# One of two bank-freeing additions moved behind a reciprocal in the attention stage

## The chip, the core and the metric

One core of a Trainium2 chip runs the kernel. The metric is the time of one execution in microseconds (us) on the device, and of a kernel the median of its runs is taken. Engines are named as in the profile: PE is TensorE (PEld its weight loads), DVE is VectorE, ACT is ScalarE, POOL is GpSimd, SP is SyncE.

## The reference

A two-layer audio tower over 64 sequences of 23 tokens (1472 tokens, width 512): a tokenizer projection, a gated power attention, a mixture of 16 experts, a second attention, and a quantized feed-forward. The change lies in the first attention alone:

```python
q = (hidden_states @ Wq).reshape(B, T, H * R, D)      # H = 8 heads of keys, R = 2 query heads each, D = 128
k = (hidden_states @ Wk).reshape(B, T, H, D)
v = (hidden_states @ Wv).reshape(B, T, H, D)
...
qk = jnp.einsum('bthd,bshd->bhts', q, k) * scale
a = qk ** DEG                                         # DEG = 2
a = jnp.where(causal, a * jnp.exp(gate), 0.0)
norm = jnp.sum(a, axis=-1) + 1e-06
y = jnp.einsum('bhts,bshd->bthd', a, v)
y = y / jnp.transpose(norm, (0, 2, 1))[..., None]
...
return y @ Wc + bc
```

## The kernel before, in words

The first attention is a loop over eight heads `i`; each head works through four chunks `c` of 368 tokens (16 sequences of 23). `g = 4 * i + c` counts the chunks. Every engine has its own program of this loop, in an order written out by hand, and the engines meet at semaphores. A matmul of full precision is made of three f16 matmuls (L935 to L937, high by high, low by high, high by low).

**PE, one chunk** (`head`, L1009 to L1060). It projects the chunk (queries, keys, values: `head_project`, 12 matmuls each), multiplies queries by keys (L1022), turns the values (L1028), and then comes to the part at issue. Where `c` is 1, 2 or 3 it runs `out_proj` for the chunk before, blocks 0 and 1, then the matmul that sums the weights (L1038, released by `b_a`, it raises `b_sm`), then blocks 2 and 3 of `out_proj`, and then waits for the normalized weights (`b_a` again) and multiplies them by the values (L1049, 32 groups of small matmuls). After it comes a piece of the next projection. In chunk 0 there is no `out_proj`; projections stand at those places.

**`out_proj` and its banks** (L989 to L998). A block is 6 matmuls that write PSUM bank 6 or 7 (`6 + blk % 2`), so blocks 1 and 3 share bank 7. Before each block PE waits until the sum that last lay in that bank has been taken out:

```python
pe.wait_ge(b_acc, free(4 * g + blk))
```

`free(n)` is `n + 1` and `b_acc` starts at 2, so block n waits for the addition number n - 2: block 2 waits for the addition of block 0, block 3 for the addition of block 1. The addition is `accumulate` on DVE (L1574 to L1580): it waits for its block (`b_wc`), adds the bank into `big` and raises `b_acc`.

**DVE, one chunk** (L1590 to L1626). It prepares the gates, makes the raw weights `a` (L1605, raises `b_a`), then, where `c` is not 0, adds blocks 0 and 1. Then it waits for the sum of weights (`b_sm`), takes its reciprocal (L1611), and multiplies the weights by it (L1612, raises `b_a`). After that come, in chunk 0, the low half of the output weights (`unit_b_lo`); in chunk 3 the low half of the next head's weights (`unit_a_lo`, L1405, for which PE waits with its next projection, `pe.wait_ge(wa_lo, i + 2)`); then the additions of blocks 2 and 3; in chunks 1 and 3 two thirds of an expert's low half (`expert_lo`, L1405); and the low half of the attention's output (L1624, raises `b_lo`, for which the later `out_proj` waits). Behind chunk 3 the head ends with all four additions of chunk 3.

**ACT** takes the projections out of PSUM (L680, L682), makes the exponentials and squares (L697, L699), the high halves of weights, and the high half of the output (L719) once L1049 is done. **SP and POOL** load and store weights for the experts and the next head.

Of the kernel before, what the change touches and what calls it, by code (L numbers as in the profile page):

```python
# [147 lines left out]
def build(nc, t, out):  # L148
    ctx = ExitStack()
    with ctx:  # L150
# [107 lines left out]
        def windows(y, x):  # L258

            return y[:].rearrange("p r t -> p (r t)").rearrange("p (n q s) -> p q n s", q=4, s=SL)[:, 2 * x:2 * x + 2]  # L260

        def weighted(x):

            return ps[:, 2 + 2 * x:4 + 2 * x, 0:REP * AT].rearrange("p q (n s) -> p q n s", s=SL)
# [1121 lines left out]
        def _(dve):  # L1386
# [20 lines left out]
            def unit_a_lo(n):  # L1407
                dve.wait_ge(wa_hi, n + 1)
                split_lo(wa[1][:].rearrange("p a b -> p (a b)"), st_a[:], wa[0][:].rearrange("p a b -> p (a b)"), wa_lo)

            def unit_b_lo(n):
                dve.wait_ge(wb_hi, n + 1)
                split_lo(wb[1][:].rearrange("p a b -> p (a b)"), st_b[:], wb[0][:].rearrange("p a b -> p (a b)"), wb_lo)
# [160 lines left out]
            def accumulate(g, c, blks=range(4)):  # L1574

                for blk in blks:
                    dve.wait_ge(b_wc, 4 * g + blk + 2)
                    acc = big[:, blk, c * CW:(c + 1) * CW]
                    V.scalar_tensor_tensor(acc, ps[:, 6 + blk % 2, 0:CW], 1.0 / (WS * AS), acc, ALU.mult,  # L1579
                                           ALU.add).then_inc(b_acc, 1)  # L1580

            def expert_lo(e, x):
                if x == 0:
                    dve.wait_ge(es_hi, e + 1)
                cols = slice(x * 1024, (x + 1) * 1024)
                split_lo(B["we_sp"][:, EW + x * 1024:EW + (x + 1) * 1024], B["we_st"][:, cols], B["we_sp"][:, cols], es_lo)

            with dve.Fori(0, HEADS) as i:
                order.enter(i, 1 + CH * 2 + 1)
                order(V.tensor_copy(B["LGh"][:], B["LG"][:, ds(i, 1), :].rearrange("p a b -> p (a b)")))  # L1590
                for c in range(CH):
                    g = CH * i + c
                    if c == 0:
                        dve.wait_ge(gr_in, 64 * (i + 1))
                        dve.sem_inc(passed, 1)
                    order(V.tensor_tensor(B["gt"][:], B["gr"][:, 4 * c:4 * c + 4, :],
                                          B["LGh"][:, 4 * c:4 * c + 4].unsqueeze(2).broadcast_to([P, 4, SL]), ALU.subtract))
                    if c == CH - 1:
                        dve.sem_inc(b_gr, 1)
                    V.tensor_tensor(B["gt"][:], B["gt"][:], mask[:].unsqueeze(1).broadcast_to([P, 4, SL]),  # L1600
                                    ALU.add).then_inc(b_g, 1)
                    dve.wait_ge(b_E, g + 1)
                    dve.wait_ge(b_sq, g + 1)

                    V.scalar_tensor_tensor(B["a"][:], B["sq"][:], eps_row[:, 0:1], B["E"][:].unsqueeze(1).broadcast_to([P, REP, AT]),  # L1605
                                           ALU.add, ALU.mult).then_inc(b_a, 1)
                    if c:
                        accumulate(g - 1, c - 1, (0, 1))
                    dve.wait_ge(b_sm, g + 1)
                    dve.sem_inc(passed, 1)  # L1610
                    order(V.reciprocal(B["rs"][:].rearrange("p r x -> p (r x)"), ps[:, 3, REP * AT:2 * REP * AT]))  # L1611
                    V.tensor_tensor(B["a"][:], B["a"][:], B["rs"][:], ALU.mult).then_inc(b_a, 1)  # L1612
                    if c == 0:
                        unit_b_lo(i)
                    if c == CH - 1:
                        unit_a_lo(i + 1)
                    if c:
                        accumulate(g - 1, c - 1, (2, 3))
                    if c % 2:
                        expert_lo(2 * i + c // 2, 0)  # L1620
                        expert_lo(2 * i + c // 2, 1)
                    for x in range(2):
                        dve.wait_ge(b_hi, 2 * g + x + 1)
                        V.tensor_tensor(windows(B["yT_lo"], x), weighted(x), windows(B["yT_hi"], x), ALU.subtract).then_inc(b_lo, 1)  # L1624
                    if c % 2:
                        expert_lo(2 * i + c // 2, 2)  # L1626
                dve.wait_ge(q_abs, 3 * i + 4)
                order(V.tensor_tensor(asum[:], asum[:], apart[:], ALU.add))
                dve.sem_inc(q_sum, 1)
                accumulate(g, c)  # L1630
                order.leave(HEADS)
# [535 lines left out]
```

## Time and profile before

| | |
|---|---|
| runs | 1394.37, 1400.38, 1400.41 us; median 1400.38 us |
| profiled execution, its own time | 1394.37 us |
| its span | 1392.6 us |
| first attention in it | from about 146 to 609 us |
| granted PE clock, whole span | 0.937 of full speed |
| PE, DVE, ACT busy | 88%, 62%, 44% |

The span is the part of the execution that the profile covers; 1.8 us of the profiled execution's time lie around it. A granted clock of 1.0 is 2.4 GHz, 0.5 is 1.2 GHz.

### The profile page before, as it was taken

How to read it: one execution, taken by the hardware profiler on the slowest of the kernel's cores; microseconds unless marked ns; L12 is line 12 of the kernel's file. 1: busy time of each engine (PE TensorE's matmuls, PEld its weight loads, DVE VectorE, ACT ScalarE, POOL GpSimd, SP SyncE). 2: the span in 40 equal slices, each digit the busy share in tenths (PEclk: the TensorE clock that was granted, in tenths of full speed). 3: DMA queues.
4: the chain of work that ended last, by engine and by line, in shares of the span. 5: the costliest groups of instructions: out<-in, count | busy, mean ns of one | idle time of the engine just before them, and what ended most of it. 6: DMA issues, size and time to landing. Idle time of an engine off the chain costs nothing.

```text
span 1392.6 us, 30551 instructions
## 1 busy us (share of the span) xinstructions
PE 1228.8 (88%) x10764; PEld 716.6 (51%) x10778; DVE 864.4 (62%) x1767; ACT 612.8 (44%) x1054; POOL 230.3 (17%) x280
## 2 busy tenths in 40 slices
PE   5999899999999999957799999999957885959997
PEld 2446566666666666635344444444524564424443
DVE  5995454655546555488844554454367677778886
ACT  3444444544445444425244444444432332246664
POOL 2220000000000000000123333233268500110000
PEclk9998999999999999985899999999977887989998
DMA  5121352444524445215147767775247600000000
GB/s 196 61 83 49 144 212 109 181 170 161 205 109 181 169 164 203 107 46 185 41 149 252 268 217 280 263 252 184 92 144 128 102 2 2 1 1 16 23 23 27
DMA packets 43277, 180.98 MB, mean 130 GB/s; under 512 B 9172, under 2 KB 10512, under 8 KB 35408
## 3 DMA queue, kind: packets, MB, share of 16 engines
q0 software_dynamic: 19744, 95.41, 20.7%
q1 hardware_dynamic: 20016, 72.15, 14.5%
q10 hardware_dynamic: 3456, 12.58, 2.6%
q8 instruction: 41, 0.67, 0.2%
q14 instruction: 20, 0.16, 0.0%
HBM read 132.39 MB, written 47.73 MB: 129 GB/s over the span
## 4 chain that ended last, share of the span: by engine, by line
PE 53%; DVE 24%; issue 12%; ACT 4%; POOL 3%; DVEq 2%; DMA 1%; another core or an unknown queue 0%; ACTq 0%; SPq 0%; POOLq 0%
PE ps L935 14%; PE ps L937 14%; PE ps L936 14%; DVE rs L1611 2%; PE ps L1049 2%; POOL h L539 2%; DVE ff L2043 2%; DVE amf L2050 2%; PE ps L1028 1%; PE ps L1123 1%; PE ps L1376 1%; DVE we_sp L1405 1%; DVE bst L1478 1%; ACT vp L682 1%; PE ps L1358 1%
## 5 line engine op out<-in xcount | busy, mean ns | idle before, releaser
L935 PE MATMUL ps<-nT_hi,wa_hi 128*128 128x368 f16 x576 | 190.4, 331 | 10.7 <-DVE wa_lo L1405 7.7
L936 PE MATMUL ps<-nT_lo,wa_hi 128*128 128x368 f16 x576 | 189.8, 330 | 0.0
L937 PE MATMUL ps<-nT_hi,wa_lo 128*128 128x368 f16 x576 | 189.1, 328 | 0.0
L1772 DVE SCALAR_TENSOR_TENSOR nrm<-ps,xg,nrm 128x256 f32<-128x256 f32 x61 | 29.5, 484 | 122.9 <-ACT nrm L749 102.0
L523 POOL DMA_INDIRECT xg<-xrow,idx x61 | 61.2, 1003 | 264.1 <-PE ps L1123 104.2
L935 PE MATMUL ps<-wide,xT 128*128 x244 | 92.8, 380 | 13.5 <-issue 8.0
L1605 DVE SCALAR_TENSOR_TENSOR a<-sq,eps_row,E 128x184 f32<-128x184 f32 x32 | 13.1, 409 | 131.3 <-ACT sq L699 131.3
L1579 DVE SCALAR_TENSOR_TENSOR wide<-ps,wide 128x368 f32<-128x368 f32 x128 | 66.8, 537 | 42.1 <-PE ps L937 42.1
L937 PE MATMUL ps<-wide,xT 128*128 x244 | 92.5, 379 | 0.0
L936 PE MATMUL ps<-wide,xT 128*128 x244 | 92.5, 379 | 0.0
L1358 PE MATMUL ps<-qw,qT 128*128 128x512 bf16 x372 | 85.7, 383 | 4.0 <-DVE ff L2043 2.6
L935 PE MATMUL ps<-yT_hi,wb_hi 128*128 128x368 f16 x256 | 82.9, 324 | 5.9 <-DVE yT_lo L1624 5.1
L936 PE MATMUL ps<-yT_lo,wb_hi 128*128 128x368 f16 x256 | 82.7, 323 | 0.0
L937 PE MATMUL ps<-yT_hi,wb_lo 128*128 128x368 f16 x256 | 82.6, 323 | 0.0
L935 PEld LDWEIGHTS ps<-nT_hi,wa_hi 128*128 128x128 f16 x576 | 58.0, 101 | 47.1 <-issue 17.0
L937 PEld LDWEIGHTS ps<-nT_hi,wa_lo 128*128 128x128 f16 x576 | 58.1, 101 | 36.8 <-issue 5.3
L936 PEld LDWEIGHTS ps<-nT_lo,wa_hi 128*128 128x128 f16 x576 | 57.9, 101 | 33.6 <-issue 4.4
L502 POOL TENSOR_TENSOR rt_out<-rt_in,neg_half 128x1 f32<-128x1 f32 (+3 forms) x54 | 33.1, 613 | 236.9 <-DVE rt_in L1417 236.9
L518 POOL DMA_DIRECT2D wsp<-we_sp x16 | 8.6, 539 | 384.5 <-DVE we_sp L1405 384.5
L751 ACT ACTIVATE hh<-nrm 128x256 f16<-128x256 f32 x73 | 30.4, 416 | 94.0 <-DVE nrm L1772 91.7
L740 ACT ACTIVATE xT<-ps 128x1024 f16<-128x1024 f16 x61 | 62.3, 1023 | 17.2 <-PE ps L1123 10.3
L744 ACT ACTIVATE hT<-ps 128x512 f16<-128x512 f16 x73 | 43.5, 596 | 49.0 <-PE ps L1140 45.6
(317 smaller groups left out, 2884.0 us busy)
## 6 DMA issues: line engine op xcount, KB each, us to landing
we_st<-in_we POOLq DMA_DIRECT2D x16, 1536.0 KB, 6.8
wsp<-we_sp POOLq DMA_DIRECT2D x16, 1536.0 KB, 5.4
wide<-wsp SPq DMA_DIRECT2D x16, 1536.0 KB
yslot<-yt POOLq DMA_DIRECT2D x61, 256.0 KB
wq_st<-in_ffq SPq DMA_DIRECT2D x24, 512.0 KB, 4.4
wq_st<-in_ffq ACTq DMA_DIRECT2D x24, 512.0 KB
wide<-in_wa SPq DMA_DIRECT2D x10, 1024.0 KB, 6.6
xt<-in_x SPq DMA_DIRECT2D x12, 512.0 KB, 3.5
```

Of the source, the lines that this page charges most:

```text
L502: nc.gpsimd.tensor_tensor(dst, src, neg_half[:, 0:src.shape[1]], ALU.pow).then_inc(done, 1)
L523: pool.indirect_dma_start(Q["xg"][:, g % 4, :].bitcast(U32), None, xrow, bass.IndirectOffsetOnAxis(ap=idx[:, g:g + 1], axis=0)).then_inc(x ...
L539: pool.indirect_dma_start(h[:, k, :], None, yslot, bass.IndirectOffsetOnAxis(ap=slot[:, k, j:j + 1], axis=0), compute_op=ALU.add).then_inc ...
L740: nc.scalar.activation(Q["xT"][:, p].rearrange("p a b -> p (a b)"), ps[:, p, :].bitcast(F16), ACT.Copy).then_inc(m_xe, 1)
L744: nc.scalar.activation(Q["hT"][:, p].rearrange("p a b -> p (a b)"), ps[:, 4 + p, 0:256].bitcast(F16), ACT.Copy).then_inc(m_he, 1)
L751: nc.scalar.activation(Q["hh"][:, p, 0, :], ht, ACT.Copy).then_inc(m_hi, 1)
L935: nc.tensor.matmul(dst, lhs[0], rhs[0], start=start, stop=False)
L936: nc.tensor.matmul(dst, lhs[0], rhs[1], start=False, stop=False)
L937: return nc.tensor.matmul(dst, lhs[1], rhs[0], start=False, stop=stop)
L1358: ins = nc.tensor.matmul(ps[:, 2 * (f % 2) + q, :], Gm["qT"][:, b, ds(k * P, P)], qw[:, q, b * FF + f * 512:b * FF + (f + 1) * 512], start ...
L1579: V.scalar_tensor_tensor(acc, ps[:, 6 + blk % 2, 0:CW], 1.0 / (WS * AS), acc, ALU.mult, ALU.add).then_inc(b_acc, 1)
L1772: V.scalar_tensor_tensor(ht, ps[:, 2 + p, FI:2 * FI], AS / WS if x is None else xgw[:, x, ds(D + e, 1)], sgt[:, p, :], ALU.mult, ALU.mult) ...
```

## The change

In chunks 1, 2 and 3 the addition of block 1 moves on DVE from ahead of the wait for the sum of weights to behind the multiply by the reciprocal. The addition of block 0 stays. In chunk 3 the moved addition stands ahead of `unit_a_lo`, and in all three it stands ahead of the additions of blocks 2 and 3. Nothing is added or removed on any engine, and the programs of PE, ACT, SP and POOL are as before.

```diff
                     if c:
-                        accumulate(g - 1, c - 1, (0, 1))
+                        accumulate(g - 1, c - 1, (0,))
                     dve.wait_ge(b_sm, g + 1)
                     dve.sem_inc(passed, 1)
                     order(V.reciprocal(B["rs"][:].rearrange("p r x -> p (r x)"), ps[:, 3, REP * AT:2 * REP * AT]))
                     V.tensor_tensor(B["a"][:], B["a"][:], B["rs"][:], ALU.mult).then_inc(b_a, 1)
-                    if c == 0:
+                    if c:
+                        accumulate(g - 1, c - 1, (1,))
+                    else:
                         unit_b_lo(i)
                     if c == CH - 1:
                         unit_a_lo(i + 1)
```

## Rows read from the trace of the kernel before

**Rows 1.** The page: busy time of each engine, share of the span, instructions.

```profile
PE 1228.8 (88%) x10764; PEld 716.6 (51%) x10778; DVE 864.4 (62%) x1767; ACT 612.8 (44%) x1054; POOL 230.3 (17%) x280
```

**Rows 2.** Busy time by stretch, one head each: the second, seventh and eighth.

```profile
203.90:261.80 57.90, 55.73 (x570) 36.13 (x569) 31.99 (x54) 27.19 (x48) 2.15 (x4) 1.00 0.43 165
...
493.40:551.30 57.90, 55.96 (x533) 36.11 (x533) 31.99 (x54) 26.54 (x45) 2.15 (x4) 0.97 0.43 165
551.30:609.20 57.90, 51.37 (x528) 33.13 (x526) 31.32 (x51) 25.10 (x44) 1.61 (x3) 0.94 0.31 119
```

**Rows 3.** Waits, 150 to 612 us: waiter, releaser, total, times, longest.

```profile
DVE a L1605 <- ACT sq L699: 130.6, 31, 6.5
...
PE ps L935 <- DVE wa_lo L1405: 7.7, 7, 1.1
...
PE ps L935 <- DVE yT_lo L1624: 5.1, 1, 5.1
```

**Rows 4.** Timeline of PE, third head, chunk 3: start, duration.

```profile
302.35 0.35 PEld L1038 LDWEIGHTS ps<-a,blk 128*128 128x128 f32 x2
...
303.75 0.32 PE L935 MATMUL ps<-yT_hi,wb_hi 128*128 128x368 f16 x1
...
304.53 0.32 PE L937 MATMUL ps<-yT_hi,wb_lo 128*128 128x368 f16 x1
...
304.99 1.10 PE L1049 MATMUL ps<-a,v 32*128 32x46 f32 x32
...
307.19 0.33 PE L935 MATMUL ps<-nT_hi,wa_hi 128*128 128x368 f16 x1 [1.10 <-DVE wa_lo L1405]
```

**Rows 5.** Timeline of DVE, the same chunk.

```profile
302.70 0.54 DVE L1579 SCALAR_TENSOR_TENSOR wide<-ps,wide 128x368 f32<-128x368 f32 x1 [0.39 <-PE ps L937]
303.16 1.30 DVE L1611 RECIPROCAL rs<-ps 128x184 f32<-128x184 f32 x1
304.49 0.35 DVE L1612 TENSOR_TENSOR a<-a,rs 128x184 f32<-128x184 f32 x1
304.76 2.28 DVE L1405 SCALAR_TENSOR_TENSOR wa_lo<-wide,wa_hi 128x2048 f16<-128x2048 f32 x1
...
310.13 0.98 DVE L1624 TENSOR_TENSOR yT_lo<-ps,yT_hi 128x368 f16<-128x368 f32 x2
```

**Rows 6.** Chunk 0 of that head: weight load of L1038, and the reciprocal.

```profile
263.79 0.35 PEld L1038 LDWEIGHTS ps<-a,blk 128*128 128x128 f32 x2
...
264.57 1.31 DVE L1611 RECIPROCAL rs<-ps 128x184 f32<-128x184 f32 x1 [2.13 <-PE ps L1038]
```

**Rows 7.** Timeline, end of that head: an addition and the block it releases.

```profile
312.55 0.54 DVE L1579 SCALAR_TENSOR_TENSOR wide<-ps,wide 128x368 f32<-128x368 f32 x1 [0.23 <-PE ps L937]
...
313.14 0.33 PE L935 MATMUL ps<-yT_hi,wb_hi 128*128 128x368 f16 x1
```

**Rows 8.** Timeline of DVE, chunk 2 of that head, where no weights follow.

```profile
290.39 0.35 DVE L1612 TENSOR_TENSOR a<-a,rs 128x184 f32<-128x184 f32 x1
290.65 0.98 DVE L1579 SCALAR_TENSOR_TENSOR wide<-ps,wide 128x368 f32<-128x368 f32 x2
292.57 0.99 DVE L1624 TENSOR_TENSOR yT_lo<-ps,yT_hi 128x368 f16<-128x368 f32 x2 [0.93 <-ACT yT_hi L719]
```

**Rows 9.** Reciprocals, third and seventh head: chunk 3 and the next chunk 0.

```profile
322.49 1.31 DVE L1611 RECIPROCAL rs<-ps 128x184 f32<-128x184 f32 x1 [2.14 <-PE ps L1038]
...
534.84 1.30 DVE L1611 RECIPROCAL rs<-ps 128x184 f32<-128x184 f32 x1
555.50 1.31 DVE L1611 RECIPROCAL rs<-ps 128x184 f32<-128x184 f32 x1 [2.14 <-PE ps L1038]
```

**Rows 10.** Stretches around the seventh and behind the eighth head's chunk 3; columns as in 2.

```profile
535.00:540.00 5.00, 3.76 (x46) 2.33 (x45) 4.97 (x6) 4.98 (x6) 0.00 (x0) 0.89 0.62 202
540.00:545.00 5.00, 5.00 (x26) 2.82 (x25) 3.99 (x6) 1.60 (x3) 0.54 (x1) 0.77 0.79 323
...
602.00:604.00 2.00, 1.90 (x7) 0.98 (x8) 1.25 (x3) 0.00 (x0) 0.53 (x1) 0.50 0.04 8
```

## The prediction

> **What bounds the kernel now.** I read the page first: PE is busy 88% of the span, DVE 62%, ACT 44% [rows 1]. That is an average over stages with different limits, so I then took the table of stretches, cut at the heads of the first attention: in a steady head PE works 55.7 of 57.9 us while DVE works 32.0 [rows 2]. The list of waits for this stage says the same from the other side: DVE sits 130.6 us, more than 4 us a chunk, until ACT has squared what PE gave it, while PE waits for DVE seven times 1.1 us for the low half of the next head's weights (L1405), and once 5.1 us for L1624 at the very end [rows 3]. So PE sets the pace. Time that PE loses in a chunk is lost, unless it falls ahead of a wait that PE has anyway; time that DVE loses is mostly free, except between L1038 and L1049, where the two engines answer each other. Last I read that place in the timeline, on PE [rows 4] and on DVE [rows 5].
>
> There, in chunk 3 of the third head, DVE adds block 1 at 302.70, takes the reciprocal at 303.16, multiplies at 304.49, and PE's L1049 starts at 304.99. PE meanwhile does blocks 2 and 3 of `out_proj`, block 3 from 303.75 with its last matmul at 304.53. Matmuls follow each other by 0.156 us ((304.53 - 303.75) / 5), so a block is 0.94 us, block 3 ends at 304.69, and PE then idles 0.30 us for the normalized weights.
>
> **What the move can give.** The reciprocal stands right behind the addition of block 1: 303.16 - 302.70 = 0.46 us on DVE's queue. But it also needs the sum of L1038. Chunk 0 shows when that alone would let it go: 264.57 - 263.79 = 0.78 us after L1038's weight load begins [rows 6]. In chunk 3 the load begins at 302.35 [rows 4], so the sum releases the reciprocal at 303.13 whatever DVE does. The move gives 0.03 us, not 0.46. The addition was hidden behind L1038.
>
> **What the move takes.** Block 3 writes the bank that block 1 filled, and PE doesn't start it before the addition of block 1. Before, that addition ended at 303.24 (302.70 + 0.54), ahead of block 3's 303.75, so the wait cost nothing. Now it comes behind the multiply. DVE: reciprocal 303.13, multiply 1.33 later at 304.46 (304.49 - 303.16), the addition 0.27 later at 304.73 (304.76 - 304.49) [rows 5]; chunk 2 shows 0.26 for the same succession to an addition [rows 8]. From the start of an addition to the block that it releases are 313.14 - 312.55 = 0.59 us [rows 7]. Block 3 therefore starts at 305.32 instead of 303.75: PE idles 1.57 us. It ends 0.94 later, at 306.26; L1049, whose weights have long been ready, follows at once: 306.26 instead of 304.99. Each of the chunks 1 and 2 so costs 1.27 us of PE time (1.57 new, less the 0.30 idle that goes).
>
> Queued behind the held block on PE are L1049 and the next projection; ACT's L719 and then DVE's L1624 wait for L1049. In chunk 2, L1624 already waited 0.93 us for ACT [rows 8], so it only moves along with PE. Behind the addition of block 1 on DVE stand those of blocks 2 and 3, and block 3's can now start only some 1.2 us later; DVE's free 130.6 us take that up [rows 3]. That slack is a queue's, and doesn't help the held block.
>
> In chunk 3 part of it is covered. PE there waited until 307.19 for L1405, which started at 304.76 [rows 4, 5]. L1405 now starts behind the addition: 304.73 + 0.46 = 305.19, 0.43 later, and the projection at 307.62. L1049 runs from 306.26 for 1.10 us to 307.36, still ahead of that. So chunk 3 costs 0.43 us, not 1.27. L1624 at 310.13 is on DVE's unbroken queue and moves by the same 0.43. Chunk 0 is untouched.
>
> A head: 1.27 + 1.27 + 0.43 = 2.97 us; eight heads: **23.8 us**. The eighth has no next projection, but DVE's queue is the same there, and PE then waits for L1624, so 0.43 holds.
>
> In the Trainium skill, PSUM — Partial Sum Buffer, section Engine vs sequencer instructions, matmuls start and complete in program order, though weight loads may be pulled ahead. By that rule L1049 can't pass the held block; L1038's load in the rows above does lie ahead of its matmul's turn, but no row shows a matmul out of order. If one could pass, the sum would be near nothing.
>
> **The clock.** L1049 together with the 1.1 us wait behind it cost PE its clock in one head of seven: there the reciprocals of chunk 3 and the next chunk 0 are 555.50 - 534.84 = 20.66 us apart instead of 322.49 - 303.16 = 19.33, so 1.33 us were lost [rows 5, 9], and the granted clock was 0.89 and 0.77 [rows 10]. The change makes 24 gaps of 1.57 us, each followed by 0.94 us of dense matmuls and L1049. Bounds: no fall at any (0), and one at each, 24 x 1.33 = 32 us. The nearest rows are those seven gaps: at one in seven, 24 gaps give 3.4 falls, 4.6 us, less the one that exists, 3.3 us. Against it, in the eighth head PE waits 5.1 us for L1624 [rows 3], and the `out_proj` behind that wait begins at 0.50 of the clock [rows 10]; this gap gets 0.84 us shorter (1.27 - 0.43), and if the clock then holds, 24 matmuls save 0.156 us each, 3.7 us. I take +1.5 us for both.
>
> The Trainium skill, TensorE: Matmul & The Clock Gate, section HAM oscillation, warns that waits recurring in a matmul loop throttle the array again each time. By this rule every gap could cost; the rows bear it out once in seven.
>
> **Sum.** 23.8 + 1.5 = 25.3 us. On the profiled execution, 1394.4 us with its 1392.6 of span, that makes 1419.7. But this is the fastest of three runs; the others took 1400.4, 6.0 more, and the median is theirs. On the median: 1400.38 + 25.3 = 1425.7 us; I say **1425 us**, 1.8% slower.
>
> **Rivals.**
> *The clock falls at most gaps.* For it: L1049 plus a shorter wait did it once. Against: in the other six it did not, and dense work stands on both sides of the new gap. At two gaps in three, 16 x 1.33 = 21 more: 1446 us. 12%.
> *The stall is absorbed.* Needs PE slack behind L1049 in chunks 1 and 2; PE's free 2.2 us a head [rows 2] are 1.1 before the projection in chunk 3 and some 0.3 per chunk before L1049, both already in the sum. Time then 1400 us. 3%.
> *Faster.* Place: the reciprocal's start. If L1038's sum were really there early and the 0.46 us of the addition held up the reciprocal, PE could win back its 0.30 us idle, 24 x 0.30 = 7.2 us: 1393 us. It decides only if block 3 isn't held, so if the addition of block 1 reaches PE within 0.59 us of the reciprocal's start (303.75 - 303.16), and the reciprocal alone lasts 1.30. 2%.
> *Chunk 3 isn't covered,* or the handover costs more than 0.59: 8 x 0.84 = 7 more, 1432 us. 10%.
> The forecast itself: 73%.
>
> **How the numbers follow.** Low end: the profiled run's level with the 3.7 us of the last `out_proj` won and no new fall, 1394.4 + 23.8 - 3.7 = 1414. High end: the median's level, the uncovered chunk 3 and six falls (8), 1400.4 + 23.8 + 7 + 8 = 1439. Faster by over 0.5% (about 7 us, what a measurement of this kernel can tell from no change): 0.02; within: 0.03; slower: 0.95.
>
> **What the profile after would show.** Each head's period 57.9 plus 3.0 us. PE waiting 24 times for DVE L1579 ahead of block 3's first L935, about 1.57 us each. The reciprocal, now behind a wait for L1038 in all chunks, only 0.03 us earlier. The wait for L1405 down from 1.1 to about 0.26. The idle ahead of L1049 gone. I am wrong if block 3 starts before the addition of block 1, if DVE's chain from L1038 to that addition is shorter than 1.6 us, or if the granted clock of the stage leaves 0.99 by much.

## The result, and the profile after

The changed kernel takes 1433.8 us (median of four runs, 1432.5 to 1437.4) beside 1397.4 us: 36.4 us slower, ratio 1.0277, 95% interval 1.0219 to 1.0337. A fifth execution, the profiled one, took 1428.7 us with a span of 1426.5, against 1394.4 and 1392.6 before: 34.3 us more. It is the fastest of the five; its granted clock over the whole span is 0.934, and those of the other four are 0.927 to 0.931. What is read from the trace below holds for it alone.

The list of waits of the changed kernel, 146 to 640 us (waiter, releaser, total us, times, longest), shows who is late now:

```profile
DVE a L1605 <- ACT sq L699: 141.8, 32, 8.1
...
DVE rs L1611 <- PE ps L1038: 35.3, 32, 2.1
...
PE ps L935 <- DVE wide L1579: 33.9, 24, 1.4
```

The last row is new: 24 times, once in each of chunks 1 to 3 of the eight heads, PE waits 1.41 us for an addition, L1579, before an `out_proj` block. PE's 7 waits for L1405 [rows 3] are gone from the list, below what it shows. The reciprocal now waits for L1038 in all 32 chunks.

The timeline of PE in the changed kernel, third head, chunk 3 (start, duration), beside [rows 4]:

```profile
314.48 0.34 PEld L1038 LDWEIGHTS ps<-a,blk 128*128 128x128 f32 x2
...
315.73 0.32 PE L937 MATMUL ps<-yT_hi,wb_lo 128*128 128x368 f16 x1
...
317.46 0.33 PE L935 MATMUL ps<-yT_hi,wb_hi 128*128 128x368 f16 x1 [1.41 <-DVE wide L1579]
...
318.25 0.32 PE L937 MATMUL ps<-yT_hi,wb_lo 128*128 128x368 f16 x1
318.50 1.11 PE L1049 MATMUL ps<-a,v 32*128 32x46 f32 x32
...
319.75 0.33 PE L935 MATMUL ps<-nT_hi,wa_hi 128*128 128x368 f16 x1
```

And of DVE, beside [rows 5]:

```profile
315.26 1.31 DVE L1611 RECIPROCAL rs<-ps 128x184 f32<-128x184 f32 x1 [0.81 <-PE ps L1038]
...
316.60 0.35 DVE L1612 TENSOR_TENSOR a<-a,rs 128x184 f32<-128x184 f32 x1
316.87 0.53 DVE L1579 SCALAR_TENSOR_TENSOR wide<-ps,wide 128x368 f32<-128x368 f32 x1
317.32 2.28 DVE L1405 SCALAR_TENSOR_TENSOR wa_lo<-wide,wa_hi 128x2048 f16<-128x2048 f32 x1
```

Block 2 ends at 315.89 (its last matmul 315.73 + 0.16), block 3 starts at 317.46: 1.57 us. (The list counts 1.41 of them, from the end of the row, 315.73 + 0.32.) From the addition's start (316.87) to the block are 0.59 us. L1049 comes 4.02 us after L1038's weight load (318.50 - 314.48); before it was 2.64 (304.99 - 302.35 in [rows 4]): 1.38 us later. The reciprocal comes 0.78 us after that load (315.26 - 314.48); before it was 0.81 (303.16 - 302.35), so the addition ahead of it had held it for 0.03 us.

**Where the 34 us are.** The reciprocals make a clock of the chunks. Between them lie, in an undisturbed head:

| from, to | before | after | |
|---|---|---|---|
| chunk 0 to 1 | 10.38 | 10.34 | -0.04 |
| 1 to 2 | 14.11 | 15.48 | +1.37 |
| 2 to 3 | 14.11 | 15.48 | +1.37 |
| 3 to the next 0 | 19.33 | 19.77 | +0.44 |
| a head | 57.93 | 61.07 | +3.14 |

From the first reciprocal to the last the stage grew from 446.29 to 482.15 us, by 35.86. Eight times the first three rows and seven times the fourth are 24.7. The rest is the granted clock. Nine of the 24 gaps are followed by a slower stretch, in which the interval is 1.1 to 1.7 us longer than in the table: all three of the first and of the fourth head, that of chunk 1 in the sixth, those of chunks 2 and 3 in the seventh. DVE's reciprocals of the fourth head:

```profile
335.03 1.31 DVE L1611 RECIPROCAL rs<-ps 128x184 f32<-128x184 f32 x1 [2.13 <-PE ps L1038]
345.38 1.31 DVE L1611 RECIPROCAL rs<-ps 128x184 f32<-128x184 f32 x1 [0.82 <-PE ps L1038]
362.51 1.31 DVE L1611 RECIPROCAL rs<-ps 128x184 f32<-128x184 f32 x1 [0.81 <-PE ps L1038]
379.63 1.31 DVE L1611 RECIPROCAL rs<-ps 128x184 f32<-128x184 f32 x1 [0.81 <-PE ps L1038]
400.56 1.31 DVE L1611 RECIPROCAL rs<-ps 128x184 f32<-128x184 f32 x1 [2.13 <-PE ps L1038]
```

They are 17.13, 17.12 and 20.93 us apart, instead of 15.48, 15.48 and 19.77. The table of stretches around the second of these gaps, that of chunk 2 (length; busy us of PE, PEld, DVE, ACT, POOL; granted clock; DMA) and the timeline of PE say why:

```profile
364.00:366.00 2.00, 1.28 (x15) 0.75 (x18) 1.24 (x4) 0.00 (x0) 0.00 (x0) 1.00 0.53 221
366.00:368.00 2.00, 2.00 (x36) 1.32 (x33) 0.95 (x3) 0.86 (x2) 0.00 (x0) 0.68 0.00 0
368.00:370.00 2.00, 2.00 (x8) 1.05 (x7) 0.86 (x3) 0.00 (x0) 0.00 (x0) 0.50 0.01 1
370.00:372.00 2.00, 2.00 (x14) 1.19 (x13) 0.00 (x0) 0.48 (x1) 0.00 (x0) 0.97 0.06 17
```

```profile
364.71 0.33 PE L935 MATMUL ps<-yT_hi,wb_hi 128*128 128x368 f16 x1 [1.41 <-DVE wide L1579]
...
365.75 1.13 PE L1049 MATMUL ps<-a,v 32*128 32x46 f32 x32
...
368.02 0.51 PE L936 MATMUL ps<-nT_lo,wa_hi 128*128 128x368 f16 x1
368.32 0.51 PE L937 MATMUL ps<-nT_hi,wa_lo 128*128 128x368 f16 x1
```

After the gap and L1049 the clock is at 1.2 GHz (0.50); the projection's matmuls follow by 0.31 us instead of 0.156. Over the nine intervals that is 13.3 us. So: 24.7 + 13.3, less the 1.3 of the one such fall before [rows 9], less 0.9 because before's first interval was itself long (11.30 us against its usual 10.38): 35.8 of the measured 35.86. Behind the last reciprocal the changed kernel is 1.6 us shorter, and 0.4 ahead of the first, which leaves the 33.9 us between the two spans; its last `out_proj` still begins at 0.50, as before's [rows 10].

### The profile page after: what moved, and what is told of

It is laid out like the page before. It is cut to its first block, busy times and chain, and to the rows that moved or that the text cites. A ratio compares the mean times of both kernels' runs of the same rounds, so it can differ in the third digit from the quotient of the medians.

```text
span 1426.5 us, 30564 instructions
## 1 busy us (share of the span) xinstructions
PE 1241.8 (87%) x10777; PEld 717.1 (50%) x10778; DVE 866.0 (61%) x1767; ACT 614.0 (43%) x1054; POOL 230.9 (16%) x280
## 4 chain that ended last, share of the span: by engine, by line
PE 52%; DVE 25%; issue 12%; ACT 4%; POOL 3%; DVEq 2%; DMA 1%; another core or an unknown queue 0%; SPq 0%; ACTq 0%; POOLq 0%
PE ps L935 14%; PE ps L937 13%; PE ps L936 13%; DVE rs L1611 2%; PE ps L1049 2%; POOL h L539 2%; DVE ff L2045 2%; DVE amf L2052 2%; PE ps L1028 1%; DVE nrm L1774 1%; PE ps L1376 1%; PE ps L1358 1%; DVE bst L1478 1%; PE ps L1123 1%; ACT vp L682 1%
## 5 line engine op out<-in xcount | busy, mean ns | idle before, releaser
L935 PE MATMUL ps<-nT_hi,wa_hi 128*128 128x368 f16 x576 | 195.6, 340 | 3.9 <-DVE nT_lo L1442 3.0
L936 PE MATMUL ps<-nT_lo,wa_hi 128*128 128x368 f16 x576 | 194.4, 338 | 0.0
L937 PE MATMUL ps<-nT_hi,wa_lo 128*128 128x368 f16 x576 | 193.5, 336 | 0.0
L935 PE MATMUL ps<-yT_hi,wb_hi 128*128 128x368 f16 x256 | 83.1, 325 | 38.6 <-DVE wide L1579 33.9
L1579 DVE SCALAR_TENSOR_TENSOR wide<-ps,wide 128x368 f32<-128x368 f32 x128 | 66.8, 537 | 46.8 <-PE ps L937 46.8
L1358 PE MATMUL ps<-qw,qT 128*128 128x512 bf16 x384 | 88.8, 386 | 2.6 <-DVE ff L2045 2.6
L719 ACT ACTIVATE yT_hi<-ps 128x368 f16<-128x368 f32 x64 | 27.7, 486 | 88.5 <-PE ps L1049 88.5
```

What stands on the lines that cost most here:

```text
L935: nc.tensor.matmul(dst, lhs[0], rhs[0], start=start, stop=False)
L936: nc.tensor.matmul(dst, lhs[0], rhs[1], start=False, stop=False)
L937: return nc.tensor.matmul(dst, lhs[1], rhs[0], start=False, stop=stop)
L1358: ins = nc.tensor.matmul(ps[:, 2 * (f % 2) + q, :], Gm["qT"][:, b, ds(k * P, P)], qw[:, q, b * FF + f * 512:b * FF + (f + 1) * 512], start ...
```

## The experiments

Each is the changed kernel with the edit shown, unless said otherwise. "Before" was timed beside each group: 1396.2 us in the first (seven runs), 1395.5 in the second (23), 1393.3 in the last (14).

**own_bank: the bank taken away as a cause, DVE's order kept.**

```diff
-    pe.wait_ge(b_acc, free(4 * g + blk))
+    own = own3 and blk == 3                   # block 3 of the deferred out_proj
+    if own:
+        pe.wait_ge(b_ev, ready(5 * (g + 1) + 4))
+    else:
+        pe.wait_ge(b_acc, free(4 * g + blk))
...
-    ins = split3(ps[:, 6 + blk % 2, 0:CW],
+    ins = split3(ps[:, 1 if own else 6 + blk % 2, 0:CW],
...                                            # ahead of the next projection into bank 1
+    pe.wait_ge(b_acc, 4 * g - 2)
```

A second such wait, with `4 * g + 2`, stands behind chunk 3, and the addition of block 3 on DVE reads bank 1.

> The changed kernel, with its order on DVE, but block 3 of the deferred out_proj (chunks 1 to 3) writes bank 1, free at that time, instead of bank 7; it waits for ACT's copy of the turned values, long done, and the next projection into bank 1 waits for the addition. Theory A (the late addition of block 1 holds block 3 at its bank): the 1.4 to 1.6 us gaps ahead of block 3 go, L1049 comes as in the kernel before, chunk to chunk 14.1 us again in chunks 1 and 2; only the 0.43 us of chunk 3 stay (L1405 behind the addition), 8 x 0.43 = 3.4 us, so about 3 us above the kernel before. Rival B (DVE's new order itself is what costs, by its chain to L1049 or to L1624): it stays 30 us or more above the kernel before.

Measured 1399.0 us, ratio 1.0030 (1.0005 to 1.0055). Third head, chunk 2, timeline of PE (L1044 is L1038 there, L1055 is L1049), and the additions of blocks 1 to 3 on DVE (L1586 is L1579):

```profile
288.34 0.47 PE L1044 MATMUL ps<-a,blk 128*128 128x184 f32 x2
...
289.43 0.32 PE L937 MATMUL ps<-yT_hi,wb_lo 128*128 128x368 f16 x1
289.58 0.32 PE L935 MATMUL ps<-yT_hi,wb_hi 128*128 128x368 f16 x1
...
290.80 1.10 PE L1055 MATMUL ps<-a,v 32*128 32x46 f32 x32
```

```profile
290.57 1.43 DVE L1586 SCALAR_TENSOR_TENSOR wide<-ps,wide 128x368 f32<-128x368 f32 x3
```

Block 3 starts at 289.58 behind block 2 with no gap, though the addition of block 1 starts only at 290.57, and the intervals between reciprocals are 14.08, 14.09 and 19.78 us (one of the seven over chunk 3 is 21.12, by a fall of the clock). The late addition costs only through the bank; what DVE's order costs by itself is the 0.45 us of chunk 3 (19.78 against 19.33), whose wait for L1405 is in the list again (10.8 us in seven). Rival B fell.

**filled: the gap kept, PE busy in it.** The ten matmuls are extra work whose result is overwritten.

```diff
+    if fill and blk == 3:
+        for x in range(10):
+            nc.tensor.matmul(ps[:, 4, 0:CW], wb[0][:, 0, 0:P], B["yT_hi"][:, 0, :], start=True, stop=True)
     pe.wait_ge(b_acc, free(4 * g + blk))
```

> The changed kernel with ten throwaway matmuls of 368 columns (1.56 us, into a part of bank 4 that L1049 overwrites) ahead of the wait of block 3, so that PE works through the gap instead of idling. Theory A with the clock (25 us of gaps, and in the profiled execution nine stretches at 1.2 GHz, some 13 us): the gaps stay as long, the clock holds through the stage, periods are 15.5, 15.5, 19.8 and 10.3 us in every head, and the time is 8 to 13 us below the changed kernel. Rival C (the 13 us over the computed 25 are no matter of the clock but of something else that the gap delays): no gain, or slower by the extra matmuls.

Measured 1424.1 us, ratio 1.0199 (1.0162 to 1.0237): 10 us below the changed kernel. The two kernels were timed in different groups, and the intervals of their ratios overlap a little (1.0219 to 1.0237), so the reading rests on the trace. Its stretch from 146 to 580 us, that of the changed kernel, and that of before:

```profile
146.00:580.00 434.00, 427.31 (x4243) 274.86 (x4244) 229.62 (x385) 194.72 (x337) 15.07 (x28) 1.00 0.43 161
```

```profile
146.00:580.00 434.00, 398.82 (x3899) 251.76 (x3900) 223.55 (x373) 189.94 (x326) 14.55 (x27) 0.96 0.41 155
```

```profile
146.00:580.00 434.00, 417.91 (x4241) 270.86 (x4242) 238.64 (x404) 204.01 (x355) 15.62 (x29) 0.99 0.44 166
```

The granted clock is 1.00 against 0.96. Every interval is an undisturbed one (15.48 to 15.50, 19.78 or 19.79), and from first to last reciprocal it takes 469.00 us, 13.15 less than the changed kernel, which is its nine slow stretches (13.3) to within 0.2. Inside the stage ten added matmuls a gap cost nothing and kept the clock. Rival C fell. The two spans differ by only 6.0 us (1420.5 and 1426.5), as behind the last reciprocal this trace takes 803.8 us and the changed kernel's 796.9. The programs there are the same, and the traces of the other kernels of this case take 797 to 804; why is not shown. So what the stage gains is not read from one time of the whole kernel.

**both_late: the dose doubled.**

```diff
-    accumulate(g - 1, c - 1, (0,))            # ahead of the wait for the sum
+    pass
...
-    accumulate(g - 1, c - 1, (1,))            # behind the multiply
+    accumulate(g - 1, c - 1, (0, 1))
```

> The additions of both block 0 and block 1 behind the multiply in chunks 1 to 3. Theory A: block 2 is held now, from 302.8 to 305.3 in the times of the third head, and block 3 follows without a wait; L1049 comes at 307.3, 2.3 us later than before in chunks 1 and 2; chunk 3 about 1.25 us later; 5.85 us a head, 47 us, and with the clock's falls 60 us or more above the kernel before. Rival B (only the order of DVE's last addition ahead of the reciprocal matters): no more than the changed kernel's 36 us.

Measured 1449.3 us, ratio 1.0379 (1.0348 to 1.0410), 53 us above before. Timeline of PE, third head, chunk 2:

```profile
303.77 0.47 PE L1038 MATMUL ps<-a,blk 128*128 128x184 f32 x2
...
306.59 0.33 PE L935 MATMUL ps<-yT_hi,wb_hi 128*128 128x368 f16 x1 [2.35 <-DVE wide L1579]
...
308.57 1.10 PE L1049 MATMUL ps<-a,v 32*128 32x46 f32 x32
```

Block 2 is held now, and one gap of 2.5 us replaces that of 1.57. The intervals of chunks 1 and 2 are 16.42 us, 2.31 over before against 2.30 expected (16.49 and 16.50 in the eighth head). Rival B fell. Chunk 3 has 21.68, 2.35 over before and 1.1 over the expected 20.6, alike in the seven heads that have a next one. The stretches and PE's first matmul behind the gap in the third head:

```profile
322.00:324.00 2.00, 0.99 (x4) 0.52 (x5) 1.97 (x5) 2.00 (x1) 0.00 (x0) 0.68 0.41 96
324.00:326.00 2.00, 2.00 (x8) 0.94 (x7) 2.00 (x2) 0.60 (x1) 0.00 (x0) 0.50 1.05 414
```

```profile
323.01 0.49 PE L935 MATMUL ps<-yT_hi,wb_hi 128*128 128x368 f16 x1 [2.35 <-DVE wide L1579]
```

The clock falls to 0.50 in chunk 3 of each of the seven, and here the first matmul behind the gap is slow already (0.49 us instead of 0.33), ahead of L1049. In the eighth head it stays at 1.00 for 8 us from the reciprocal. Behind the sixteen gaps of chunks 1 and 2 it never fell. So the falls of 24 gaps were 7 and not most, and "60 us or more" was too high.

**chunk3_only: the addition moved in chunk 3 alone.**

```diff
-    accumulate(g - 1, c - 1, (0,))
+    accumulate(g - 1, c - 1, (0,) if c == 3 else (0, 1))
...
-    if c:
+    if c == 3:
         accumulate(g - 1, c - 1, (1,))
-    else:
+    if c == 0:
         unit_b_lo(i)
```

> The addition of block 1 moved in chunk 3 alone. Theory A (most of the stall in chunk 3 lies under the wait for L1405): the period over chunk 3 grows by 0.44 us, 3.5 us in all, plus 1.1 us for each fall of the clock there (at most eight): 1401 to 1409 us beside 1397. Rival D (chunk 3 is not covered): 1.37 us each, 11 us, plus falls.

Measured 1399.4 us, ratio 1.0035 (1.0006 to 1.0065). PE waits for L1579 8 times, 11.4 us in all, and still the interval over chunk 3 is 19.79 us, 0.46 over before: the stall lies under the wait for L1405. Two of seven intervals are long (20.89, 21.05), by a fall of the clock; before had one. Rival D fell.

**between: the addition between reciprocal and multiply.**

```diff
     order(V.reciprocal(...))
+    if c:
+        accumulate(g - 1, c - 1, (1,))
     V.tensor_tensor(B["a"][:], B["a"][:], B["rs"][:], ALU.mult).then_inc(b_a, 1)
     if c:
-        accumulate(g - 1, c - 1, (1,))
+        pass
     else:
         unit_b_lo(i)
```

> The addition of block 1 between the reciprocal and the multiply. Theory A (what counts is when that addition ends): it starts at 304.46 in the times of the third head of before, 0.27 earlier than in the changed kernel; block 3 at 305.05; the period of chunks 1 and 2 grows by 1.10 over 14.11 instead of 1.37; chunk 3 by 0.43 as there; 0.54 us a head less than the changed kernel, 4 us, plus or minus falls of the clock. Rival (the multiply, first or last, sets L1049): periods as in the changed kernel, 15.48.

Measured 1428.1 us (1420.7 to 1436.9), ratio 1.0256 (1.0205 to 1.0306): by the time alone it can't be told from the changed kernel. The trace tells it: the intervals of chunks 1 and 2 are 15.31 us, 1.20 over before (1.10 expected), and not 15.48. DVE in chunk 2 of the third head:

```profile
296.64 1.31 DVE L1611 RECIPROCAL rs<-ps 128x184 f32<-128x184 f32 x1 [0.81 <-PE ps L1038]
298.07 0.54 DVE L1579 SCALAR_TENSOR_TENSOR wide<-ps,wide 128x368 f32<-128x368 f32 x1
298.53 0.34 DVE L1614 TENSOR_TENSOR a<-a,rs 128x184 f32<-128x184 f32 x1
```

The addition starts 1.43 us behind the reciprocal, not the 1.33 that had been taken from the multiply at that place; this is the 0.10 us missing. What sets L1049 in chunks 1 and 2 is when the addition is done. The interval over chunk 3 is 19.87 us in three heads and 21.08 to 21.17 in the four others, the first, third, fifth and seventh, where the clock falls; in chunks 1 and 2 it never does.

**early_sum, early_all, early_yt: the order turned the other way.** With block 3 in bank 1, the sum can be made earlier on PE instead of the addition later on DVE.

```diff
# early_sum (over own_bank), on PE
-    out_proj(g - 1, c - 1, (0, 1))
+    out_proj(g - 1, c - 1, (0,))
     pe.wait_ge(b_a, 2 * g + 1)
     nc.tensor.matmul(ps[:, 3, REP * AT:2 * REP * AT], B["blk"][:], ...)
...
-    out_proj(g - 1, c - 1, (2, 3), True)
+    out_proj(g - 1, c - 1, (1, 2, 3), True)
# early_all (over early_sum): on DVE unit_a_lo(i + 1) ahead of the addition of block 1; on PE, chunk 0:
-    head_project(g + 1, 1, 0)
+    head_project(g + 1, 1, 0, lambda: weight_sum(g))    # L1038 in its middle
# early_yt (over early_all): in chunk 3 all three expert_lo pieces behind L1624
```

> The kernel with block 3 in bank 1, and L1038 moved up on PE from behind block 1 to behind block 0; DVE's order as in the changed kernel. Theory A: the reciprocal starts 0.9 us earlier, so the normalized weights are there before block 3 ends; the idle ahead of L1049 (0.3 us, of which 0.09 is the handover) goes in chunks 1 to 3, and in chunk 3 L1405 starts 0.5 us earlier than before and PE's wait for it shrinks by as much. 0.9 us a head, 7 us: 1389 beside 1396. Rival (the idle ahead of L1049 is a cost of switching to its small matmuls, not a wait): the periods of chunks 1 and 2 stay 14.1, and only chunk 3's 0.5 us are won, 4 us.

Measured 1387.9 us, ratio 0.9955 (0.9938 to 0.9972). A steady head takes 57.01 us, 0.92 less than before (9.44 + 13.90 + 13.90 + 19.77). The interval over chunk 1 or 2 falls from 14.11 to 13.90, so the rival fell: of the 0.30 us ahead of L1049, 0.21 was a wait and 0.09 stays with L1049 itself.

> As early_sum, and in chunk 3 L1405 (next head's weights) ahead of the addition of block 1, and in chunk 0 L1038 in the middle of the projection that stands at block 0's and 1's place. Theory A: chunk 3's wait for L1405 shrinks by about 1.0 us altogether, chunk 0 wins 0.2 us; 1.6 us a head, 13 us: 1384 beside 1396, perhaps 1 to 3 us less again where the clock no longer falls in chunk 3. Rival (as for early_sum): 8 us.

Measured 1389.8 us, ratio 0.9961 (0.9944 to 0.9979), no better than early_sum. Its head is 56.83 us, not the 56.3 expected. Waits of PE in early_all and then in early_yt, 150 to 600 and 150 to 620 us:

```profile
PE ps L935 <- DVE yT_lo L1639: 8.9, 8, 4.8
PE ps L935 <- DVE wa_lo L1418: 2.6, 7, 0.4
```

```profile
PE ps L935 <- DVE wide L1592: 4.8, 8, 0.6
PE ps L935 <- DVE wa_lo L1418: 2.6, 7, 0.4
PE ps L935 <- DVE yT_lo L1639: 2.5, 1, 2.5
```

What was won at the weights (L1418 is L1405 there) was given back 4.5 us later (310.30 against 305.80 in the third head) at the attention's low half (L1639 is L1624).

> As early_all, and in chunk 3 the low half of the attention's output ahead of the three expert pieces on DVE. In early_all PE gained at L1405 but gave it back at L1624's results: a wait of 0.6 us in seven heads and of 4.8 us in the eighth. Theory A: both shrink, the first to nothing, the second to about 2.4 us; a steady head takes 56.2 us instead of 56.8; 6 to 7 us below early_all, 1383 beside 1395. If the clock holds through the shorter wait of the eighth head, some 3 us less again. Rival (the expert pieces, later now, hold up ACT or the expert transfers): no gain over early_all's 1389.8.

Measured 1385.6 us, ratio 0.9937 (0.9918 to 0.9956). The steady head stayed at 56.82: the 0.6 us of seven heads didn't go but moved on, now to an addition (L1592 is L1579) that stands behind the expert pieces, which is the bank wait of this case again. Only the last head's wait shrank, from 4.8 to 2.5 us. Its median is the lowest of the three, 0.6% below the kernel before, but the three can't be told apart: the intervals of their ratios overlap, and their spans are 1384.1, 1384.5 and 1384.7 us.

## Why the prediction was right, and where it missed

- *The move gives 0.03 us.* Right: 0.78 us from L1038's load to the reciprocal [rows 6], and the same 0.78 after. In own_bank, where the bank is out of play, the intervals of chunks 1 and 2 are 0.02 to 0.03 us shorter than before: DVE's order gave that and cost nothing else there.
- *Block 3 is held 1.57 us.* Right to the hundredth, and own_bank shows that the bank is the cause: with another bank for block 3 the gap is gone.
- *L1049 follows block 3 at once, 1.27 us late.* Short by 0.1: L1049 starts 0.25 us after block 3's last matmul, not 0.16. I had counted before's 0.30 us idle as all wait; 0.09 of it is a handover that stays (early_sum). Twice a head, 1.6 us in all.
- *Chunk 3 costs 0.43.* Right: 0.44, and 0.46 in chunk3_only. The wait for L1405 is not 0.26 us but 0.14 (from L1049's end at 319.61 to 319.75), since L1049 is 0.1 late.
- *The clock, +1.5 us.* This is the term that was mis-sized. One gap in seven was taken to lose the clock, 3.4 of 24; in the profiled execution nine did, 13.3 us, 12 net of before's one. I had also set 1.8 us against it (3.3 less 1.5) for the last `out_proj`, whose clock did not recover. filled removes all nine. The prediction had named a stage clock that leaves 0.99 by much as a sign of being wrong, and it left: 0.96 from 146 to 580 us. Seven gaps of 1.1 us behind L1049 were a poor sample for 24 of 1.57 us ahead of it. Why nine fell and fifteen did not stays open: heads with the same intervals had three falls or none.
- *The rival "the clock falls at most gaps"* (1446 us) put 16 falls on top of the forecast's 3.4 and did not come; with nine in all it came a third of the way. Absorbed and faster fell: the intervals of chunks 1 and 2 grew by 1.37 us each. That chunk 3 isn't covered fell in chunk3_only.

The sum was 25.3 us; the medians differ by 36.4, and the traces by 34.3. That 1433.8 us lies inside the stated 1414 to 1439 is in part luck: the upper end held 7 us for an uncovered chunk 3, which did not come, and stood on a median of 1400.4 that a fourth run lowered to 1397.4. Without the 7 us it would have been 1432.

The section HAM oscillation of TensorE: Matmul & The Clock Gate in the Trainium skill tells of a loop in which a wait for DMA behind each tile, longer than the gaps here, throttles the array every time. Here the clock fell behind nine gaps of 24 and not behind 15, so "each time" does not carry over to these gaps.

## What to carry to other kernels

With two banks in turn, the addition that empties a bank is on PE's path: before moving it, find the block that reuses the bank and see when it would start. Moving work out of the way of a reciprocal gains only what the reciprocal doesn't wait for anyhow. And price a new short stall on PE with what it can do to the clock behind it, which here came to 12 us beside 25 of stall; filling the stall with throwaway matmuls, as in filled, tells the two apart.

## What had not been expected of the hardware

- A gap of 1.57 us on PE, followed by 0.94 us of dense matmuls and L1049's 1.1 us of small ones, brought the granted clock to 0.50 in nine cases of 24, with 1.1 to 1.7 us lost each. In both_late gaps of 2.5 us did so in none of 16 in chunks 1 and 2 but in seven of eight in chunk 3, and in between only in chunk 3, in every second head. The length of a gap alone doesn't decide; what does was not found.
- The ten throwaway matmuls of 368 columns (1.56 us) in each gap kept the clock at 1.00 from 146 to 580 us, and lengthened no interval.
